# Another order of the work in the head and at the end of interference

### What is the reference?

```python
f = jnp.cos(phase) * strength[..., None]
sup_r = jnp.einsum('bijd,bjd->bd', f, R)
sup_i = jnp.einsum('bijd,bjd->bd', f, I)
norm = jnp.sqrt(jnp.sum(sup_r ** 2 + sup_i ** 2, axis=-1, keepdims=True) + 1e-08)
sup_r = sup_r / norm
sup_i = sup_i / norm
mr = sup_r @ meas_Mr.T - sup_i @ meas_Mi.T
mi = sup_r @ meas_Mi.T + sup_i @ meas_Mr.T
amp = jnp.sqrt(mr ** 2 + mi ** 2)
out = jax.nn.gelu(_ln(amp @ post_W.T + post_b, post_g, post_be), approximate=False)
...
h = jnp.concatenate([z, r_x], axis=1)
h = jnp.maximum(h @ W_top1 + b_top1, 0.0)
h = jnp.maximum(h @ W_top2 + b_top2, 0.0)
y = h @ W_top3
```

### Which lines change?

In interference's last chunk (and in its fourth), take_top comes ahead of the norm's inverse, and its wait for the store stands apart from it, ahead of the reading of tile 3. The splits of the first two measurement weights come before that wait, and the real and imaginary parts, the other two weight splits, the negation and the cosine's weights behind it come in another order. The measurement multiplies first both components by the real weights, then both by the imaginary ones.

Scalar engine, interference:

```diff
             def take_top(half):
                 act.wait_ge(top_used, TILES // 2 * (half + 1))
+                act.wait_ge(norm_sum, CHUNKS // 2 * half + 3)
                 for mt in range(DK):
                     act.activation((z, unit)[mt // 2][:, mt % 2, NT - 1, :], ps[:, 4 + mt, :], ACT.Identity,
                                    bias=keep["top_bias"][:, mt:mt + 1]).then_inc(top_out, 1)
-                act.wait_ge(top_stored, 32 * (half + 1))
 
             def inverse(c, n):
...
                 act.activation(amp[:, mt, :], ps[:, 4 + 2 * (mt % 2), :], ACT.Square).then_inc(meas_sq, 1)
 
             def chunk(c):
+                ends = isinstance(c, int) and c % 4 == 3
                 take(c, 2)
                 inverse(c, 2)
                 negate_a(c, 3)
...
                     split_hi(c + 1, 0)
                 if not first(c):
                     norm_squares(c - 1)
+                if ends:
+                    take_top(c // 4)
+                if not first(c):
                     norm_inverse(c - 1)
-                begin_weights(c, 1)
-                if isinstance(c, int) and c % 4 == 3:
-                    take_top(c // 4)
                 if last(c):
                     for t in range(M_TILES):
                         split_meas(t)
+                begin_weights(c, 1)
+                if ends:
+                    act.wait_ge(top_stored, 32 * (c // 4 + 1))
                 take(c, 3)
+                if last(c):
+                    x_part(RE)
                 inverse(c, 3)
-                if not last(c):
+                if last(c):
+                    x_part(IM)
+                    split_meas(2)
+                    split_meas(3)
+                else:
                     negate_a(c + 1, 0)
                     split_hi(c + 1, 1)
-                else:
-                    x_part(RE)
-                    split_meas(2)
                 if not first(c):
                     scale_sup(c - 1)
                 if last(c):
-                    x_part(IM)
-                    split_meas(3)
+                    negate()
                 begin_weights(c, 3)
-                if last(c):
-                    negate()
-                else:
+                if not last(c):
                     split_hi(c + 1, 2)
                     take(c + 1, 0)
                     negate_a(c + 1, 1)
```

Vector engine and tensor engine, interference:

```diff
                 weigh(c, 2)
                 if not first(c):
                     norm_refine(c - 1)
-                if not last(c):
+                if last(c):
+                    x_rest(RE)
+                else:
                     split_lo(c + 1, 1)
                 unit_vector(c, 3)
                 if last(c):
-                    x_rest(RE)
+                    x_rest(IM)
                     split_meas(2)
+                    split_meas(3)
                 pair(c, 3)
-                if last(c):
-                    x_rest(IM)
-                    split_meas(3)
                 pair(c, 4)
                 weigh(c, 3)
...
-                for bank, wt, comp in ((real, 0, RE), (imag, M_TILES, RE), (imag, 0, IM), (real, M_TILES, NEG)):
+                for bank, wt, comp, begin in ((real, 0, RE, True), (imag, 0, IM, True), (imag, M_TILES, RE, False),
+                                              (real, M_TILES, NEG, False)):
...
-                        pe.matmul(ps[:, bank, :], hi, x_hi, start=comp == RE and kt == 0, stop=False)
+                        pe.matmul(ps[:, bank, :], hi, x_hi, start=begin and kt == 0, stop=False)
                         pe.matmul(ps[:, bank, :], hi, x_lo, start=False, stop=False)
-                        last = pe.matmul(ps[:, bank, :], lo, x_hi, start=False, stop=comp != RE and kt == DK - 1)
-                    if comp != RE:
-                        last.then_inc(measured, 1)
+                        step = pe.matmul(ps[:, bank, :], lo, x_hi, start=False, stop=not begin and kt == DK - 1)
+                    if not begin:
+                        step.then_inc(measured, 1)
```

In the head, the first batch half's post layer comes ahead of the imaginary half's turn; all of the second half's measurement and its post layer and means come ahead of the first half's top layers; and the top layers of both halves come last. The split operands of the second half go to the tiles of the real, imaginary and negated parts, and the banks are given out anew:

```diff
-        T_AMP, T_Z, T_H1 = 0, DK, 2 * DK
+        AMP, Z, H1 = range(3)
+        TURN = {(0, AMP): 0, (0, Z): 4, (1, AMP): 8, (1, Z): 12, (0, H1): 16, (1, H1): 20}
+        B_POST, B_MEAN, B_TOP1, B_TOP2, B_TOP3 = (4, 0), (0, 0), (4, 0), (2, 6), (4, 5)
+        B_MEAS = 4
+
+        def hi_of(hb, what):
+            return x_hi[:, (RE, IM, NEG)[what], :, :] if hb else c_hi[:, :, :]
+
+        def lo_of(hb, what):
+            return x_lo[:, (RE, IM, NEG)[what], :, :] if hb else c_lo[:, :, :]
+
+        def top_x(hb):
+            return act_b if hb else amp
...
-            load_top_x(0)
-            load_top_x(1)
+            sp.wait_ge(c_split, TURN[1, AMP] + DK)
+            load_top_x(0, amp_in)
+            sp.wait_ge(summed, 12)
+            load_top_x(1, top_x_in)
...
                 if hb:
-                    act.wait_ge(top2, 2)
-                act.activation(c_hi[:, mt, :], amp[:, mt, :], ACT.Identity).then_inc(c_hi_done, 1)
+                    act.wait_ge(measured, 2 * DK - 1)
+                act.activation(hi_of(hb, AMP)[:, mt, :], amp[:, mt, :], ACT.Identity).then_inc(c_hi_done, 1)
```

Scalar engine, head (its order):

```diff
-            x_part(RE)
-            x_part(IM)
             split_w(0)
             split_w(1)
             for mt in range(DK):
                 amplitude(0, mt)
-            split_w(2)
-            split_w(3)
-            negate()
-            split_w(4)
-            split_w(5)
+            x_part(RE)
+            for i in range(2, 6):
+                split_w(i)
             act.wait_ge(bias_in, 16)
             post(0)
+            x_part(IM)
+            negate()
             for i in range(6, W_LOADS):
                 split_w(i)
             square(0)
...
             z(0)
             square(1)
             square(2)
-            h1(0)
-            h2_out(0)
             for mt in range(DK - 1):
                 amplitude(1, mt)
-            result(0)
             square(DK - 1)
             amplitude(1, DK - 1)
             post(1)
             deviation(1)
             z(1)
+            h1(0)
+            h2_out(0)
+            result(0)
             h1(1)
             h2_out(1)
             result(1)
```

Vector engine, head:

```diff
-            x_part(RE)
-            x_part(IM)
             split_w(0)
             split_w(1)
             for mt in range(DK):
-                split_c(0, T_AMP, mt, amp)
+                split_c(0, AMP, mt, amp)
+            x_part(RE)
             for i in range(2, 6):
                 split_w(i)
+            x_part(IM)
             sum_tiles(0)
             for i in range(6, W_LOADS):
                 split_w(i)
...
             normalise(0)
             add_squares(1)
             add_squares(2)
-            top1_out(0)
             for mt in range(DK - 1):
-                split_c(1, T_AMP, mt, amp)
+                split_c(1, AMP, mt, amp)
             add_squares(DK - 1)
-            split_c(1, T_AMP, DK - 1, amp)
+            split_c(1, AMP, DK - 1, amp)
             sum_tiles(1)
             variance(1)
             normalise(1)
+            top1_out(0)
...
             def top1_out(hb):
-                dve.wait_ge(top_x_in, 16 * (hb + 1))
+                if hb:
+                    dve.wait_ge(top_x_in, 16)
+                else:
+                    dve.wait_ge(amp_in, 32)
+                x = top_x(hb)
                 for mt in range(DK):
                     dve.wait_ge(top1, 4 * hb + mt + 1)
-                    dve.tensor_tensor(act_b[:, mt, :], ps[:, 4 + mt, :], act_b[:, mt, :], ALU.add).then_inc(top1_sum, 1)
+                    dve.tensor_tensor(x[:, mt, :], ps[:, B_TOP1[hb] + mt, :], x[:, mt, :], ALU.add).then_inc(top1_sum, 1)
                 for mt in range(DK):
-                    dve.wait_ge(c_hi_done, 12 * hb + T_H1 + mt + 1)
-                    dve.scalar_tensor_tensor(out=c_lo[:, mt, :], in0=act_b[:, mt, :], scalar=0.0,
-                                             in1=c_hi[:, mt, :].bitcast(F32), op0=ALU.max,
+                    dve.wait_ge(c_hi_done, TURN[hb, H1] + mt + 1)
+                    dve.scalar_tensor_tensor(out=lo_of(hb, H1)[:, mt, :], in0=x[:, mt, :], scalar=0.0,
+                                             in1=hi_of(hb, H1)[:, mt, :].bitcast(F32), op0=ALU.max,
                                              op1=ALU.subtract).then_inc(c_split, 1)
```

Tensor engine, head:

```diff
             def measure(mt, steps):
-                real, imag = 2 * (mt % 2), 2 * (mt % 2) + 1
+                real, imag = B_MEAS + 2 * (mt % 2), B_MEAS + 2 * (mt % 2) + 1
+                if mt < 2:
+                    pe.wait_ge(post_out, 4 * mt + 4)
                 if 0 in steps and mt >= 2:
                     pe.wait_ge(meas_sq, 2 * mt - 2)
 
...
                     bank, w, comp = order[step]
                     if comp == NEG:
                         pe.wait_ge(x_neg, 1)
+                    else:
+                        pe.wait_ge(x_split, comp + 1)
                     pe.wait_ge(w_split, 4 if w == MEAS_R else 6)
...
             def top_1(hb):
                 pe.wait_ge(var, 4 * hb + 3)
```

(116 more changed lines are left out.)

### Where does the old version spend its time?

How to read it: one execution, slowest core, us unless ns; L and a number is a source line. 1 busy time by engine, 2 the same in 40 slices (tenths; PEclk the granted TensorE clock), 3 DMA queues, 4 the chain that set the end, 5 groups by cost and what they waited for, 6 DMA issues and landing times. The chain is left out here.

```text
span 2931.5 us, 37958 instructions
## 1 busy us (share of the span) xinstructions
PE 2826.2 (96%) x14416; PEld 2320.7 (79%) x14416; DVE 1312.7 (45%) x1707; ACT 1019.0 (35%) x1444; POOL 236.9 (8%) x379
## 2 busy tenths in 40 slices
PE   8999999999999999999799999999899999999787
PEld 6888887888878888888688888888777888788675
DVE  4322223248121361111265554554432599899543
ACT  3222212235121351111253444443343444444353
POOL 2411010001000010000100000000000100010000
PEclk9999999999999999999999999999999999999889
DMA  5543342324123352122231111112776443434220
GB/s 181 169 166 126 126 166 71 107 90 143 54 72 106 105 162 76 49 78 75 72 116 45 49 38 48 50 57 72 187 215 200 144 129 115 144 116 142 69 97 15
DMA packets 175723, 311.04 MB, mean 106 GB/s; under 512 B 17042, under 2 KB 80546, under 8 KB 175396
## 3 DMA queue, kind: packets, MB, share of 16 engines
q1 hardware_dynamic: 139428, 187.31, 21.6%
q0 software_dynamic: 36224, 122.79, 12.2%
HBM read 210.94 MB, written 99.09 MB: 106 GB/s over the span
## 5 line engine op out<-in xcount | busy, mean ns | idle before, releaser
L492 PE MATMUL enc_acc<-enc_src_hi,enc_w_hi 128*128 128x512 f32 x2048 | 800.5, 391 | 19.3 <-DVE enc_w_lo L357 11.2
L493 PE MATMUL enc_acc<-enc_src_lo,enc_w_hi 128*128 128x512 f32 x2048 | 798.3, 390 | 0.0
L496 PE MATMUL enc_acc<-enc_src_hi,enc_w_lo 128*128 128x512 f32 x2048 | 631.5, 390 | 0.0
L357 DVE TENSOR_TENSOR enc_w_lo<-enc_w_stage,enc_w_hi 128x512 fp32r<-128x512 f32 x256 | 177.0, 693 | 941.6 <-ACT enc_w_hi L258 941.6
L258 ACT ACTIVATE enc_w_hi<-enc_w_stage 128x512 fp32r<-128x512 f32 x256 | 162.1, 634 | 990.1 <-PE enc_acc L496 988.8
L492 PEld LDWEIGHTS enc_acc<-enc_src_hi,enc_w_hi 128*128 128x128 f32 x2048 | 385.3, 188 | 107.1 <-issue 18.0
L496 PEld LDWEIGHTS enc_acc<-enc_src_hi,enc_w_lo 128*128 128x128 f32 x2048 | 385.1, 188 | 80.3
L493 PEld LDWEIGHTS enc_acc<-enc_src_lo,enc_w_hi 128*128 128x128 f32 x2048 | 385.4, 188 | 79.2
L905 PE MATMUL att_ps<-att_s_hi,att_w_hi 128*128 128x512 f32 x512 | 203.2, 397 | 15.4 <-DVE att_s_lo L777 13.0
L906 PE MATMUL att_ps<-att_s_lo,att_w_hi 128*128 128x512 f32 x512 | 200.3, 391 | 0.0
L907 PE MATMUL att_ps<-att_s_hi,att_w_lo 128*128 128x512 f32 x512 | 199.9, 391 | 0.0
(11 more groups left out here) (230 smaller groups left out, 4020.4 us busy)
## 6 DMA issues: line engine op xcount, KB each, us to landing
enc_w_stage<-w_enc SPq DMA_DIRECT2D x256, 256.0 KB, 2.7
pre<-enc_out_stage POOLq DMA_DIRECT2D x128, 256.0 KB, 2.6
keep_carry<-pre POOLq DMA_DIRECT2D x32, 512.0 KB, 3.6
mixed<-att_out_st SPq DMA_DIRECT2D x32, 512.0 KB, 3.1
attn<-out_out_st SPq DMA_DIRECT2D x16, 1024.0 KB, 4.9
keep_carry<-attn SPq DMA_DIRECT2D x32, 512.0 KB, 3.9
int_top<-top_x POOLq DMA_DIRECT2D x31, 512.0 KB, 4.7
int_top<-top_w POOLq DMA_DIRECT2D x31, 512.0 KB, 5.3
```

The lines of the kernel that those rows point to most:

```text
L357: dve.tensor_tensor(w_lo[:, k % RING, :], w_stage[:, k % RING, :], w_hi[:, k % RING, :].bitcast(F32), ALU.subtract).then_inc(w_ready, 1)
L492: pe.matmul(acc[:, 2 * mt + h, :], hi, src_hi[:, k, cols], start=k == 0, stop=False)
L493: pe.matmul(acc[:, 2 * mt + h, :], hi, src_lo[:, k, cols], start=False, stop=False)
L496: last = pe.matmul(acc[:, 2 * mt + h, :], lo, src_hi[:, k, cols], start=False, stop=k == KT - 1)
```

### How fast was the old version?

| | before |
|---|---|
| median of 3 runs | 2932.71 us |
| lowest, highest | 2930.21, 2933.98 us |
| profiled execution: time | 2933.23 us |
| profiled execution: span | 2931.5 us |
| PE busy | 2826.2 us (96%) |
| PEld busy (weight load) | 2320.7 us (79%) |
| DVE (VectorE) busy | 1312.7 us (45%) |
| ACT (ScalarE) busy | 1019.0 us (35%) |
| mean granted TensorE clock | 0.985 |

### What was expected?

TensorE was taken to bound the kernel (96% busy); 11.4 us from interference's last chunk, 1 from its fourth and 3.5 from the head made 16 us in all, giving 2917 us, range 2908 to 2926.

### Did it help?

Faster: a run takes 0.61% less time than it did.

The changed kernel takes 2916.07 us (median of four runs, 2912.42 to 2918.24), against 2932.87 us for the kernel before (four runs, 2930.21 to 2933.98). The ratio is 0.9939, with a 95% interval of 0.9927 to 0.9952: 16.8 us faster. The profiled execution has a span of 2916.5 us (2931.5 us before).

What follows compares the result with a forecast made beforehand.

Steps and rivals of the forecast that it cites:

- The last chunk: End of interference: earlier copy of partial sums, weight splits in the store's wait and earlier low parts win 11.4 us.
- The step: Interference's last chunk: ScalarE issues partial sums late, waits 5.90 us for their store, delaying TensorE's needs; copying some 4.5 us earlier helps.
- The predicted moments: Interference's last chunk: store's end near 2719 instead of 2723, imaginary turn 2721, first real step 2725, last wait over near 2730.3.
- The fourth chunk: Interference's fourth chunk: the same early copy may win TensorE's 2.0 us wait for the partial sums; counted as 1 us.
- The head: Head: earlier first layer, and top layers moved to the end: 51 us there against 35 plus 19.5, 3.5 us won.
- that start: Head's start: the first layer needs the amplitudes alone, so it starts near 2798.2 instead of 2802.0.
- The imaginary turn behind it: Head's start: the imaginary turn now follows the first layer on TensorE, costing about 2 us, plus some 1 us for its low part.
- about 6.5 us of new idle: Head's end: the first half's second top layer waits for VectorE, still normalising, so about 6.5 us of idle come back.
- The rival: Head's end: new waits keep most of the last 72 matmuls at lower clock, about 14 us; about 2940 us; slower 0.04.
- VectorE's added work in interference: Interference, part of the slower case: VectorE's added work takes interference's gain away, helping to give about 2940 us.

### Why was the prediction right, and where its sum was not?

The forecast was 2917 us, faster by 16, of which 11.4 us in interference's last chunk, 1 us in the fourth and 3.5 us in the head. Measured were 2916.07 us. The total is right partly because errors cancel: interference gave 17.4 us in the traces where 12.4 were counted, and the head 0.5 us less than nothing where 3.5 were counted.

The main cause is the order of ScalarE's work at the end of each half of the batch. With interference's change alone, and the head left as it was, the kernel took 2915.95 us, the changed kernel's time; with the head's change alone it took 2932.74 us, against 2933.65 us before. Within interference, copying the top layer's sums out ahead of the norm's inverse, instead of two steps later, gave 9.6 us by itself (2924.03 us), and with only that copy put back the changed kernel took 2926.06 us, 10.0 us more. The other 7 to 8 us are the rest of the new order. In the last chunk the traces tell the parts apart by the end of TensorE's last wait, counted from the norm's squares: it came 4.2 us earlier with the early copy alone, 5.5 us earlier with all the rest and the copy late, and 11.5 us earlier with both. With the copy late, tile 3 was read no earlier than before (2724.90 against 2725.02 us), so the 5.5 us come from what stands behind that reading: the real and imaginary parts copied at once, both their low parts ahead of the next cosine, and the measurement's real weights first. Which of these three gives how much, no run took apart. The 1.8 us that neither gives alone fit the two weight splits (1.99 us), which run during the wait for the store only when both are there.

**The last chunk, as predicted.** The step was that ScalarE waits 5.90 us for a store that it had itself started late, and that everything TensorE needs next stands behind that wait. The copy began 1.2 us after the chunk's norm began instead of 5.6, so 4.3 us earlier (4.5 in the forecast); the wait went to 2.14 us and TensorE's three waits from 13.2 to 5.2 us in all. The predicted moments were 2719 for the store's end, 2721 for the imaginary turn, 2725 for the first real step and 2730.3 for the last wait's end. The trace after ran 2.4 us ahead of that of before when the chunk's norm began (2706.85 against 2709.26); with that put back, its rows say 2718.9, 2720.9, 2725.0 and 2730.2. The Trainium skill (PSUM — Partial Sum Buffer, Engine vs sequencer instructions) says that ScalarE's queue is strictly first in, first out. The trace before agrees: the weight splits, which did not need the store, began only at 2723.11, with the store's landing.

**The last chunk, mis-sized.** It gave 13.1 us and not 11.4: 11.5 us up to the end of the last wait, and 1.5 us behind it. The term left out is the clock. The fifteen steps, 180 matmuls, behind the last wait took 42.65 us before, with eight of them near the start 0.43 us apart again, and 41.10 us after, all at 2.4 GHz. The windows of that stretch (its length, the busy time of PE, PEld, DVE, ACT and POOL with their instructions, TensorE's granted clock, DMA share, GB/s), before:

```profile
2741.60:2784.50 42.90, 42.65 (x180) 34.84 (x180) 20.14 (x26) 7.76 (x13) 0.00 (x0) 0.96 0.12 43
```

and after:

```profile
2727.70:2769.00 41.30, 41.10 (x180) 33.72 (x180) 25.49 (x32) 10.48 (x15) 0.00 (x0) 1.00 0.20 70
```

**The fourth chunk, mis-sized.** I counted 1 us of a wait of 2.0 us; it gave 4.3 us. The stretch from this chunk's norm to the next one's took 55.9 us in all three kernels with the early copy (the change, interference's change alone, the copy alone), and 60.2 to 60.5 us in all three without it. Before, TensorE's first matmul of the second half's top sums waited 1.97 us for ScalarE to copy the first half's out, and then the clock fell:

```profile
2493.35 0.55 PE L1745 MATMUL int_ps<-int_top 128*128 128x512 f32 x1 [1.97 <-ACT int_unit L1424]
```

The windows before show it (the same columns):

```profile
2490.00:2495.00 5.00, 3.03 (x11) 2.06 (x11) 3.69 (x5) 3.21 (x6) 0.00 (x0) 0.86 0.17 64
2495.00:2500.00 5.00, 5.00 (x19) 4.06 (x18) 1.02 (x2) 2.08 (x3) 1.45 (x2) 0.80 0.87 261
```

Two such windows in the kernel after hold 23 matmuls each at a clock of 1.00; here they hold 11 and 19, which is 16 matmuls or 3.6 us at 0.227 us each. So the wait cost its length and most of that again in slow matmuls. Most of the rest is a later wait of 0.8 us for a negated tile, of which 0.2 us is left.

**The head, wrong.** The forecast took its 3.5 us from the head's end: 35 us from the second half's means to the kernel's end and 19.5 us of top layers to be moved there, against 51 us with them there. At the head's start it had the first layer 3.8 us earlier and some 3 us of turn and low part behind it, so by its terms the first means 0.8 us earlier. Two steps failed: that start, and at the end the clock of the second half's means. First the start. The first layer began 10.7 us after the head's first transpose (13.8 before, 10.0 in the forecast), held up by the amplitudes' transfer, which took 7.7 us where it took 7.2. The imaginary turn behind it was counted rightly at about 2 us (1.91 us), and so was its low part at 1 us (0.68 us and a slow first matmul). Not in the forecast was that the measurement now writes the four banks that this first layer uses, so it must wait until ScalarE has emptied them, and ScalarE is late. The timeline of ScalarE after:

```profile
2794.82 1.06 ACT L1941 ACTIVATE head_w_hi<-head_w_stage 128x1024 fp32r<-128x1024 f32 x1 [5.12 <-DMA head_w_stage<-w_head]
2797.10 1.06 ACT L1941 ACTIVATE head_w_hi<-head_w_stage 128x1024 fp32r<-128x1024 f32 x1 [1.22 <-DMA head_w_stage<-w_head]
2798.07 0.67 ACT L1978 ACTIVATE head_act_a<-head_ps,head_bias 128x512 f32<-128x512 f32 x1
```

It waits for two weight tiles first and takes up the layer's result 14.7 us after the layer began (2798.07 less 2783.37), where before it did so after 11.9 (2813.82 less 2801.95); TensorE then waits 1.63 us for it. The first means came 39.9 us into the head, 1.5 us later than before (38.3) and not earlier. The rows of the first means, before and after:

```profile
2826.48 1.88 PE L2167 MATMUL head_ps<-head_sums,head_mean_w 128*128 128x512 f32 x4
2812.52 1.88 PE L2191 MATMUL head_ps<-head_sums,head_mean_w 128*128 128x512 f32 x4
```

From the end of the second half's means to the kernel's end I counted 51 us, with about 6.5 us of new idle in it. That held: 52.0 us (2916.5 less 2864.53; 35.3 before) and 6.35 us. The layers moved there save 19.2 us between the two halves' means (67.8 before, 48.6 after). But the second half's four mean matmuls themselves, behind their unchanged wait of 3.12 us, took 3.44 us at a clock of 0.56 where they had taken 1.95 at 1.00, so the end of the head won 1.0 us and not 3.5.

Two more traces of each head, from kernels that differ only ahead of it, say the same. With the new head the first means came after 39.0 and 39.1 us, and from the second means' start to the end it took 54.1 and 54.2 us (55.4 above); the stretch between the means is 48.6 us in all three. With the old head these are 38.3 and 35.0 us, 37.2 and 38.7 us (37.2 above), and 67.8 us in all three; the one of 35.0 us began at the higher clock. Against the old heads that began at the lower one, the start loses 0.7 to 1.6 us and the end wins 1.0 to 2.4, and what is left is no more than single traces scatter. Over the whole head, in the traces before and after, TensorE stands still for 24.4 us instead of 25.9, and its 480 matmuls take 2.1 us more, at a clock of 0.90 instead of 0.91: idle time was moved to places where it again ends in low-clock matmuls, and hardly removed.

**The rival**, that the new waits near the end leave TensorE at its lower clock through most of the last 72 matmuls and make the kernel slower, did not come: the first fourteen of the 24 matmuls after the 6.35 us wait ran at the lower clock (0.43 us apart), six and seven of them in two other traces of the new head, and of the 72 that follow none but the first of each layer was slower than the rest. Nor did VectorE's added work in interference take the gain away: TensorE's last wait there, which is for VectorE, ended 11.5 us earlier.

### What carries over to other kernels?

When an engine waits for a store of its own making, look first at how early the producing copy could be issued, and at what stands behind the wait without needing it: here the two, with the new order of the splits behind the wait, were worth 17 us of 2933 with no work left out. Filling a long wait of TensorE in a tail with other layers wins only what the waits between those layers do not give back, so count each layer's evacuation and each bank's emptying anew in the new order. And a short wait on TensorE should be priced with the matmuls at lower clock behind it: 2.0 us of wait cost 3.6 us.

### What did the runs show of the hardware?

A wait of only 1.97 us on TensorE, at a granted clock of 1.00 in the ten microseconds before it, was followed by eight matmuls 0.43 us apart, at a granted clock of 0.50, which is 1.2 GHz, before they were 0.23 us apart again. The Trainium skill (TensorE: Matmul & The Clock Gate, What's actually happening) says that the slow clock is the default and activity releases it; the traces agree in so far as every low stretch here stands behind a wait, but a wait of 1.47 us near the end was followed by only one slow matmul (0.47 us).

The same head, instruction by instruction, took 143.34, 141.43 and 143.27 us in three traces. In the second, the 32 transposes at its start ran at a clock of 1.00 and took 3.69 us; in the first they ran at 0.55 and took 6.51. The wait ahead of them was the same, 3.83 and 3.84 us. Nor was it the work ahead of it: the changed kernel has the same interference as the second, the same wait of 3.84 us, and began its head at a clock of 0.50. So the length of a wait does not alone tell whether the clock has fallen behind it, and the head that began at the higher clock reached its first means 3.3 us sooner (35.0 against 38.3 us) and was 1.9 us shorter in all, more than the new order of the head was worth.
